# A new order of VectorE, ScalarE, GpSimd and queue work around FFN tiles 0 to 2 of a decoder layer

### What does this kernel compute?

```
x1 = layernorm(x + attention(x))
x2 = layernorm(x1 + fake_quant(x1) @ fake_quant(ctx))
logits = x2 @ W_router.T                  # 8 experts
w = softmax(logits); top 2, divided by their sum
hw = (x2 @ A.T) * w_of_its_expert         # 8 x 16 values per token
out = layernorm(x2 + x2 @ W_base.T + b_base + 2 * hw @ B)
```

### Which lines change?

On VectorE, `split_hw(1)` moves from behind the second-norm statistics of tiles 6 and 7 to right behind the statistics of output tile 0, ahead of the step that waits for their power. `split_x2T(2, 0)` moves between the statistics of tile 6 and their mean. The sum and statistics of output tile 1 come ahead of the statistics of tile 7. ScalarE, GpSimd and the DMA queue follow: `copy_x2T(2)` comes right behind `scale_product(7)`, the load of x2 tile 3 ahead of the store of tile 6, and the output tiles 0 and 1 ahead of tiles 6 and 7 of x2.

```diff
             load_x2(2, 0)
-            store_x2(6)
             load_x2(3, 1)
             store(0, 0)
+            store_x2(6)
+            store(1, 1)
             store_x2(7)
-            store(1, 1)
...
             scale_product(7)
+            copy_x2T(2)
             normalise_out(0, 0)
             normalise_x2(6)
+            normalise_out(1, 1)
             normalise_x2(7)
-            copy_x2T(2)
-            normalise_out(1, 1)
...
             rstd2(6)
+            rstd("ve3", "rstd3", 2, 0)
             rstd2(7)
-            rstd("ve3", "rstd3", 2, 0)
...
-            def output_sum(n, par, i):
+            def output_stats(n, par, i):
...
                 stats(r3[:, par, :], 0, n + 1, "st3", "mv3", "ve3")
+
+            def output_mean(n):
                 minus_mean(0, n + 1, "rstd3", "nm3")
...
-                    output_sum(n, par, i)
+                    output_stats(n, par, i)
+                    output_mean(n)
...
             route(1)
-            output_sum(0, 0, 0)
+            output_stats(0, 0, 0)
+            split_hw(1)
+            output_mean(0)
             product_stats(6)
+            split_x2T(2, 0)
             second_mean(6)
             add_product(7)
+            output_stats(1, 1, 0)
             product_stats(7)
+            output_mean(1)
             second_mean(7)
-            split_hw(1)
-            split_x2T(2, 0)
-            output_sum(1, 1, 0)
```

### Where does the old version spend its time?

The page is one execution under the profiler, slowest core; times in us unless marked ns, Lnnn a source line. Parts: engine busy times, 40 slices in busy tenths (PEclk is TensorE's granted clock), DMA queues, the critical chain, the costliest instruction groups (busy, mean ns, idle before and its releaser), DMA issues.

```text
span 721.9 us, 11825 instructions
## 1 busy us (share of the span) xinstructions
PE 705.7 (98%) x3511; PEld 530.1 (73%) x3511; DVE 467.1 (65%) x833; ACT 426.1 (59%) x919; POOL 279.4 (39%) x206
## 2 busy tenths in 40 slices
PE   6989999999999999999999999999999999899996
PEld 5868668667677686686776866766767777788885
DVE  5887556466575574575665745567688589765574
ACT  5458668677686686776866856864567672311111
POOL 5573160170162153143134158836645643211120
PEclk9999999999999999999999999999999999999998
DMA  8666436426436335344443376836833421331101
GB/s 287 169 199 218 115 83 198 125 72 201 112 90 198 88 107 182 103 117 132 150 111 97 101 228 176 251 128 200 276 100 139 160 75 60 120 110 62 59 30 59
DMA packets 55732, 98.97 MB, mean 137 GB/s; under 512 B 10896, under 2 KB 21520, under 8 KB 54800
## 3 DMA queue, kind: packets, MB, share of 16 engines
q1 hardware_dynamic: 55408, 98.13, 44.4%
q10 hardware_dynamic: 288, 0.39, 0.2%
HBM read 56.41 MB, written 16.65 MB: 101 GB/s over the span
## 4 chain that ended last, share of the span: by engine, by line
PE 86%; issue 5%; DVE 3%; POOL 2%; SPq 2%; DMA 1%; ACT 1%; POOLq 0%; DVEq 0%; ACTq 0%
PE bank L469 55%; PE bank L595 8%; PE bank L609 8%; PE bank L565 8%; PE bank L720 3%; SPq L254 2%; PE bank L746 1%; PE bank L521 1%; DMA w_raw<-in_wqkv 1%; PE bank L735 1%; DVE st L1480 1%; POOL wb_lo L1212 1%; PE bank L705 0%; POOL xb L1220 0%; POOL mv L1201 0%
## 5 line engine op out<-in xcount | busy, mean ns | idle before, releaser
L878 ACT ACTIVATE probs<-bank 128x512 f32<-128x512 f32 x256 | 152.1, 597 | 119.6 <-PE bank L595 116.1
L1406 DVE TENSOR_REDUCE m_col<-bank 128x1 f32<-128x512 f32 x256 | 173.0, 687 | 76.7 <-PE bank L565 75.9
L883 ACT ACTIVATE bank<-bank,m_col 128x512 f32<-128x512 f32 x256 | 169.3, 661 | 17.8 <-DVE m_col L1406 16.2
L469 PE MATMUL bank<-big_hi,w_hi 128*128 128x512 f32 x384 | 157.0, 409 | 5.5 <-DVE big_lo L1301 5.5
L469 PE MATMUL bank<-big_lo,w_hi 128*128 128x512 f32 x384 | 153.0, 398 | 0.0
L469 PE MATMUL bank<-big_hi,w_lo 128*128 128x512 f32 x384 | 151.5, 394 | 0.0
L565 PE MATMUL bank<-kp,qp 96*128 96x512 f32 x256 | 101.5, 396 | 0.7 <-ACT bank L883 0.7
L595 PE MATMUL bank<-qp,kp 98*128 98x512 f32 x256 | 101.0, 398 | 0.0
L469 PEld LDWEIGHTS bank<-big_hi,w_hi 128*128 128x128 f32 x384 | 73.5, 191 | 24.3 <-DVE big_lo L1301 5.7
L469 PEld LDWEIGHTS bank<-big_hi,w_lo 128*128 128x128 f32 x384 | 73.1, 190 | 17.1
L469 PEld LDWEIGHTS bank<-big_lo,w_hi 128*128 128x128 f32 x384 | 73.7, 192 | 14.8
(11 more groups left out here) (141 smaller groups left out, 1111.4 us busy)
## 6 DMA issues: line engine op xcount, KB each, us to landing
w_raw<-in_wqkv SPq DMA_DIRECT2D x7, 1536.0 KB, 7.3
c_raw<-in_ctx SPq DMA_DIRECT2D x16, 512.0 KB, 4.0
qp<-q_hi SPq DMA_DIRECT2D x128, 64.0 KB, 2.0
kp<-k_hi SPq DMA_DIRECT2D x124, 64.0 KB, 2.0
big_raw<-in_xT SPq DMA_DIRECT2D x16, 256.0 KB, 5.9
qp<-q_lo SPq DMA_DIRECT2D x64, 64.0 KB, 2.0
c_scratch<-c_q SPq DMA_DIRECT2D x16, 256.0 KB, 2.2
r_all<-r_scratch SPq DMA_DIRECT2D x64, 64.0 KB, 2.0
```

The source lines that it names most:

```text
L469: mm = nc.tensor.matmul(dst, lhs[a], rhs[b], start=(k == 0 and n == 0) if first is None else False, stop=(k == last_k and n == 2))
L878: nc.scalar.activation(probs[:, j, t, :], bank(ST0 + i % 2), ACT.Exp).then_inc(sem["exp_ok"], 1)
L883: nc.scalar.activation(bank(max_bank(s, n)), bank(max_bank(s, n)), ACT.Exp, bias=m_col[:, n:n + 1], accum_out=l_col[:, 1 - par, n:n + 1]). ...
L1406: nc.vector.reduce_max(m_col[:, n:n + 1], bank(max_bank(s, n)), AX, negate=True).then_inc(sem["rowmax"], 1)
```

### How fast was the old version?

| what | value |
|---|---|
| median of 3 runs | 723.29 us (723.2 to 723.49) |
| the profiled execution, its own time | 723.71 us |
| its span in the profile | 721.9 us |
| TensorE busy | 705.7 us, 98% |
| VectorE busy | 467.1 us, 65% |
| ScalarE busy | 426.1 us, 59% |
| GpSimd busy | 279.4 us, 39% |
| mean granted TensorE clock | 0.995 |

### What happened to the run time?

The edit hardly moved the run time (-0.38%).

The changed kernel takes 720.5 us (median of 7 runs, 719.78 to 722.05), the kernel before 723.29 us (7 runs, 722.77 to 724.32). The ratio is 0.9962, with a 95% interval of 0.995 to 0.9973, so the kernel is 2.8 us or 0.4% faster: a small gain, but clear of the noise.

A forecast was written before the change was run, and what follows sets the result against it. The prediction took TensorE to bound the stretch: removing its wait and slow clock saves 2.5 + 1.7 = 4.2 us, a new wait gives back 1.8, net 2.4 us, hence 720.9 us, range 719.3 to 722.5.

The forecast's parts named there:

- The wait and the clock on TensorE: Before the expert products of tile 1, idle 2.44 us, then products slowed by a lower clock: 2.5 + 1.7 = 4.2 us.
- TensorE bounds this stretch: From the transpose of tile 1's routed values on, TensorE sets the time and its one wait is the target.
- VectorE's new arrival: VectorE starts routing tile 2 near 626.8 and delivers its routed values near 630.6; TensorE is there at 628.9.
- The part given back: At the transpose of tile 2's routed values, TensorE waits some 1.8 us for VectorE, taken off the 4.2 us.
- if the cast escaped: In tile 2's routing, the cast, 1.45 us before, avoids GpSimd's bias addition; the time is then nearer 720 us.
- a second fall of the clock behind the new wait: After TensorE's new wait for tile 2's routed values, a lower clock costs another 1.3 us: about 722.2 us.
- the bias addition would lie over both the routing of tile 2 and the split of x2 tile 3: Late means of tile 7 delay GpSimd's addition; TensorE's wait grows to 4 us, clock stays low: 725.0 us; slower 0.04.

### Why was the prediction right?

The forecast was 720.9 us, 2.4 us under the kernel before, with a range of 719.3 to 722.5. Measured were 720.5 us and a gain of 2.8 us.

- **The main cause.** Two paths of equal length ended at the transpose of the routed values of FFN tile 2. On TensorE it was the work of one tile, an idle 2.44 us and slow products behind it, with TensorE free at 632.25 + 0.88 = 633.13 us (0.88 is what lies between the starts of its last two transposes where neither waits). On VectorE it was the work between two routings with 4.40 us of idle time, with the values there at 632.82 + 0.29 = 633.11. The change shortens both, TensorE's by more: it then stands idle for 1.40 us until VectorE delivers. The gain is therefore what VectorE's path lost. Its idle time fell by 2.70 us (4.40 to 1.70), and the stretch between the two transposes by 2.85 us (19.53 to 16.68).
- **Shortening TensorE's path alone does not pay.** With only the split of the routed values moved early, the kernel took 723.38 us. With TensorE's wait filled by ten extra products, so that the clock stayed full, it took 723.27. With the same products and the copy of x2 tile 2 early, which takes 1.75 us of waiting out of VectorE's path, it took 721.88. So about half of the gain is shown by these two shortenings; the rest is read from the two stretches in the traces. VectorE's path shortened alone was not run.
- **The wait and the clock on TensorE.** The forecast put them at 2.5 + 1.7 = 4.2 us, and the traces bear the size out: expert products and hidden values took 4.89 us at a mean granted clock of 0.66 over 622 to 627 us (part at 1.2 GHz, part at 2.4) and take 3.13 at 2.4 GHz now. The splits that remove the wait ended at 614.15 us for the routed values and 617.94 for the x2 tile (forecast 614.6 and 619). The step that TensorE bounds this stretch was half of the truth: VectorE bounded it as much, and of the 4.2 us nothing came back in the run with the filled wait. The forecast came out right because it set VectorE's new arrival against the 4.2 us.
- **The part given back.** The forecast let the routing of tile 2 start near 626.8 and its values come near 630.6, and TensorE wait 1.8 us. They came at 629.84, and the wait was 1.40 us. Measured from the transpose of the routed values of tile 1 (613.63 before, 613.22 after) the values came 16.6 us behind it, where the forecast makes 630.6 - 613.63 = 17.0. The routing began 13.0 us behind it (forecast 13.2) and took 3.61 us, as it had taken 3.62 in the kernel before (629.49 to 633.11), where the forecast had counted 2.3 + 1.45 = 3.75 and let the values come 3.8 us behind its start. The forecast's own times make the wait 630.6 - 628.9 = 1.7 us, and it took off 1.8. These small terms together are the 0.4 us by which the gain was undersized.
- **The cast and GpSimd.** The forecast expected the cast of the expert indices to meet GpSimd's bias addition again. It did, for 1.44 us, where it is 0.17 with the addition held back. The forecast also put the time nearer 720, some 0.9 us under its 720.9, if the cast escaped. That step failed: with the addition held back the wait of TensorE fell by 0.17 us only and the kernel took 720.26, which is not clear of the 720.5, because the exponential, behind two normalisations on ScalarE, ended at 628.00, only 0.2 us before the point at which VectorE had gone on behind the long cast (628.19). The Trainium skill, in "SBUF — State Buffer", section "Who interferes with whom", says that a cast of VectorE can contend with GpSimd for a shared pair of ports, and that the one that issues first has it for the whole instruction. The traces agree: in the changed kernel the cast begun at 626.83 ended at 628.27, and the addition, begun at 625.86, at 628.25.
- **The swap of statistics.** Putting the output sum of tile 1 ahead of the statistics of tile 7 brings nothing. Without it the kernel took 719.85 us, under the changed kernel by 0.65, with overlapping intervals (0.9935 to 0.9962 and 0.995 to 0.9973 of the kernel before).
- **The ways to a worse time.** The forecast feared a second fall of the clock behind the new wait. It did not come: the clock was 1.00 in the stretch from 630 to 638 us behind the idle 1.40 us. It also feared that the bias addition would lie over both the routing of tile 2 and the split of x2 tile 3, with a wait of 4 us and 725.0 us. The addition ran from 625.86 to 628.25 and met the routing alone; the cast at that split began at 630.80 and took its usual 0.68 us.

### What carries over to other kernels?

A wait of the busiest engine is worth its length only if no other engine arrives as late at the next meeting point. Compute, for that point, when each engine would be there without its waits, and look for the helper whose own idle times fill the same stretch; where two paths tie, test each of them apart and then both together. On the helper engine, put ready work into the gaps between a statistic and the power it waits for, and remember that a small instruction inherits the queue in front of it and the neighbour that holds its ports.

### What was not expected of the hardware?

The granted clock fell behind an idle time of 2.44 us of TensorE in the trace of the kernel before (0.66 over 622 to 627 us), but not behind one of 2.81 us in the traced run with only the split of the routed values of tile 1 moved early. The same stretch in that run, with its length, the busy time of TensorE, its weight loads, VectorE, ScalarE and GpSimd, the granted clock, the share of the DMA engines and GB/s:

```profile
622.00:627.00 5.00, 4.40 (x26) 3.88 (x27) 4.35 (x6) 0.55 (x2) 0.00 (x0) 1.00 0.57 230
```

So the length of the idle time alone does not tell whether the clock falls; what else decides it is not shown by these runs. The Trainium skill, in "TensorE: Matmul & The Clock Gate", section "What's actually happening", says that the number of products that run slow while the clock warms up differs between runs of the same kernel. The runs here agree in that the mean granted clock differs from run to run of one kernel: 0.994 to 0.999 over eleven runs with only the split moved, where the three at 0.994 took 724.84 to 725.62 us and the five at 0.997 or more 722.71 to 723.52. No two traces of one kernel show where it fell.

A longer instruction moved a wait and did not add to it: when GpSimd's bias addition was held back and started just behind the routed values of tile 2, the cast at the split of x2 tile 3 took 2.33 us instead of 0.68, and cost nothing, since VectorE then waited 2.81 us for TensorE instead of 4.46.
